# Attention stage of a Mamba and cross-attention kernel on one core: batches pipelined, o in four column tiles, scores in two row tiles

### What does this kernel compute?

```python
h = concat([silu(cond @ pre_w1) @ pre_w2, x])          # 4 batches, 64 + 512 rows, 256 channels
for l in range(4):
    h = h + mamba_block(rmsnorm(h, norm_w[l]), ...)    # not touched
x = rmsnorm(h, final_norm_w)[:, 64:, :]                # 4 x 512 x 256
xn, yn = layernorm(x, ln1), layernorm(ctx, ln2)        # ctx: 4 x 64 x 192
q = (xn @ Wq).heads(16)                                # 16 heads of 16 channels
k, v = split((yn @ Wkv).heads(16))                     # 64 keys per batch
o = softmax(q @ k.T * 16 ** -0.5) @ v
x = x + (o @ Wproj + bproj)
x = x + (gelu(layernorm(x, ln3) @ W1 + b1) @ W2 + b2)  # hidden 1024
```

### Which lines change?

Only `attention_block` changes. The loops over batches are written out in Python. In batch b the front of batch b+1 and the tail of batch b-1 (variance and scaling of its third norm, all of its MLP) are issued between the query tiles of b, and result halves between the o and projection matmuls of b. `x1`, `qT`, `aT`, `xr` get two buffers; the front has its own `sqf`, `rsf`, `xmf` and PSUM bank `pf`, the end its own `sqo`, `rso`, `xmo` and bank `po`. The front of batch 0 is issued between the steps of the context norm. `kblk` and `vblk` (keys and values spread with zeros) are built once for all batches, by VectorE and ScalarE out of PSUM, not per batch by GpSimd.

The scores of a query tile were two matmuls with 128 input rows and 512 columns; now they are four with 64 input rows and 256 columns, on partitions 0 to 63 and 64 to 127. o was, per group of 128 channels, four accumulating matmuls with 128 output partitions; now it is four with 32 output partitions each, beside one another in `po`.

```diff
             def scores(b, t):
...
                 for g in range(G):
-                    mm = nc.tensor.matmul(sc[:, g * GH:(g + 1) * GH, :].rearrange("p h k -> p (h k)"),
-                                          qT[:, g, t * P:t * P + P], kblk[:, g].rearrange("p h k -> p (h k)"),
-                                          start=True, stop=True)
+                    for r in range(2):
+                        part = slice(HALF_P * r, HALF_P * r + HALF_P)
+                        at = GH * r + RH * g
+                        mm = nc.tensor.matmul(sc[:, at:at + RH, :].rearrange("p h k -> p (h k)"),
+                                              qT[b % 2][part, g, t * P:t * P + P],
+                                              kblk[part, g, b].rearrange("p h k -> p (h k)"),
+                                              start=True, stop=True)
                 mm.then_inc(sc_mm, 1)
...
-                for g in range(G):
-                    project(b, f"o{g}", [(vblk[:, g, P * j:P * j + P], aT[:, g * PG + j, :]) for j in range(PG)])
+            def heads(b, g):
...
+                for j in range(PG):
+                    mm = nc.tensor.matmul(po[W * j:W * j + W], vblk[:, b, g, j, :], aT[b % 2][:, pair_at(g, j), :],
+                                          start=True, stop=True)
+                mm.then_inc(o_mm, 1)
...
+            ctx_mean()
+            ms(0)
+            ctx_var()
+            pe.wait_ge(w_in, 128)
+            mean1(0)
+            keys()
+            values()
+            var1(0)
+            query(0, 0)
+            query(0, 1)
...
+            for b in range(B):
+                behind, ahead = b > 0, b + 1 < B        # the calls (b - 1) run if behind, (b + 1) if ahead
                 scores(b, 0)
+                    var3(b - 1)
+                    ms(b + 1)
                 scores(b, 1)
+                    hidden(b - 1, 0, 1)
+                scores(b, 2)
+                    mean1(b + 1)
+                    hidden(b - 1, 2)
                 turn(b, 0)
+                    hidden(b - 1, 3)
+                scores(b, 3)
                 turn(b, 1)
+                    hidden(b - 1, 4)
+                    var1(b + 1)
+                    hidden(b - 1, 5)
                 turn(b, 2)
+                    hidden(b - 1, 6, 7)
                 turn(b, 3)
+                    query(b + 1, 0)
+                    result(b - 1, 0, 0)
+                heads(b, 0)
+                    query(b + 1, 1)
+                    result(b - 1, 0, 1)
+                heads(b, 1)
+                    result(b - 1, 1, 0)
+                project(b, 0)
+                    result(b - 1, 1, 1)
+                project(b, 1)
+                mean3(b)
+            var3(B - 1)
             hidden(B - 1, *range(KH))
...
         @block.scalar
...
             for b in range(B):
+                    rstd3(b - 1)
+                exps(b, 0)
+                    shift3(b - 1)
+                    rstd1(b + 1)
+                exps(b, 1)
+                unload(b, 0)
+                    square2(b + 1)
+                exps(b, 2)
+                unload(b, 1)
+                    rstd2(b + 1)
+                    shift1(b + 1)
+                exps(b, 3)
+                unload(b, 2)
+                unload(b, 3)
+                    query_out(b + 1, 0)
+                    gelu(b - 1)
+                heads_out(b, 0)
+                    query_out(b + 1, 1)
+                heads_out(b, 1)
+                    square1(b + 2)
+                square3(b)
...
         @block.vector
...
             for b in range(B):
                 softmax_shift(b, 0)
+                    scale3(b - 1)
                 softmax_shift(b, 1)
+                    scale1(b + 1)
+                    hidden_out(b - 1, 0)
                 normalise(b, 0)
+                    hidden_out(b - 1, 1)
                 softmax_shift(b, 2)
+                    centre1(b + 1)
+                    hidden_out(b - 1, 2)
                 normalise(b, 1)
+                    hidden_out(b - 1, 3)
                 softmax_shift(b, 3)
+                    hidden_out(b - 1, 4)
                 normalise(b, 2)
+                    scale2(b + 1)
+                    hidden_out(b - 1, 5)
                 normalise(b, 3)
+                    hidden_out(b - 1, 6, 7)
+                    result_out(b - 1, 0)
+                residual(b, 0)
+                    result_out(b - 1, 1)
+                residual(b, 1)
+                centre3(b)
```

More of the change, by code:

```diff
@@ L892, in attention_block @@
         crs = sb("crs", [PC, CT])
[L893 to L901, removed]
+        kmask = sb("kmask", [P, RH, PRE])
+        kblk = sb("kblk", [P, G, B, RH, PRE])
+        vblk = sb("vblk", [P, B, G, PG, W])
+        sqf = sb("sqf", [P, KD, S])
+        rsf = sb("rsf", [P, S])
+        xmf = sb("xmf", [P, KD, S])
         xn = sb("xn_l1", [P, KD, S])
-        qT = sb("qT", [P, G, S])
+        x1 = [sb(f"x1_{p}", [P, KD, S]) for p in range(2)]
+        qT = [sb(f"qT{p}", [P, G, S]) for p in range(2)]
         ex = [sb(f"ex{p}", [P, HEADS, PRE]) for p in range(2)]
@@ L906, in attention_block @@
         den = [sb(f"den{p}", [P, HEADS]) for p in range(2)]
-        aT = sb("aT", [P, PAIRS, S])
+        aT = [sb(f"aT{p}", [P, PAIRS, S]) for p in range(2)]
         oT = sb("oT", [P, KD, S])
-        xr = sb("xr", [P, KD, S])
+        xr = [sb(f"xr{p}", [P, KD, S]) for p in range(2)]
+        sqo = sb("sqo", [P, KD, S])
+        rso = sb("rso", [P, S])
+        xmo = sb("xmo", [P, KD, S])
         xn3 = sb("xn3", [P, KD, S])
@@ L912, in attention_block @@
         res = sb("res", [P, KD, S])
-        pj = [psum(f"pj{p}", [P, BANK]) for p in range(2)]
+        pf = psum("pf", [P, BANK])
+        po = psum("po", [P, BANK])
         sc = psum("sc", [P, HEADS, PRE])
@@ L944, in attention_block @@
         aT_ok = sem("aT_ok")
[L945 to L989, removed]
+        o_mm = sem("o_mm")
+        o_out = sem("o_out")
+        p_mm = sem("p_mm")
+        xr_ok = sem("xr_ok")
+        mean3_mm = sem("mean3_mm")
+        xm3_ok = sem("xm3_ok")
+        sq3_ok = sem("sq3_ok")
+        var3_mm = sem("var3_mm")
+        rs3_ok = sem("rs3_ok")
+        xs3_ok = sem("xs3_ok")
+        xn3_ok = sem("xn3_ok")
+        hid_mm = sem("hid_mm")
+        hid_out = sem("hid_out")
+        gelu_ok = sem("gelu_ok")
+        res_mm = sem("res_mm")
+        res_out = sem("res_out")
+        stored = [sem(f"stored{j}") for j in range(KD)]
+        pair_at = lambda g, j: PG * (j // 2) + 2 * g + j % 2
+        x_of = lambda b: h[:, :, b, PRE:T]
         block = ctx.enter_context(nc.Block())
@@ L1008, in _ @@
+            for kd in range(KD):
+                sp.wait_ge(stored[kd], 16 * B)
         @block.gpsimd
         def _(pool):
[L1010 to L1023, removed]
-                for g in range(G):
[L1025 to L1039, removed]
@@ L1041, in _ @@
         @block.tensor
         def _(pe):
[L1043 to L1052, removed]
@@ L1070, in _, with mean_of @@
-            for b in range(B):
-                for odd in range(2):
[L1072 to L1080, removed]
-                return [(ones[:], t[:, k, :]) for k in range(KD)]
+            def mean_of(bank, t):
+                for k in range(KD):
+                    mm = nc.tensor.matmul(bank[:], ones[:], t[:, k, :], start=k == 0, stop=k == KD - 1)
+                return mm
@@ new lines, in ctx_mean, with ctx_var @@
+            def ctx_mean():
+                pe.wait_ge(c_in, 48)
+                pe.wait_ge(zeroed, 2)
+                for k in range(KC):
+                    mm = nc.tensor.matmul(mj[0][:, 0:CT], ones_c[:], cT[:, k, :], start=k == 0, stop=k == KC - 1)
+                mm.then_inc(c_mean_mm, 1)
+            def ctx_var():
+                pe.wait_ge(c_sq, 1)
+                for k in range(KC):
+                    mm = nc.tensor.matmul(mj[1][:, 0:CT], ones_c[:], cq[:, k, :], start=k == 0, stop=k == KC - 1)
+                mm.then_inc(c_var_mm, 1)
@@ new lines, in keys, with values @@
+            def keys():
+                pe.wait_ge(c_norm, KC)
+                for g in range(G):
+                    for k in range(KC):
+                        mm = nc.tensor.matmul(mj[g][:, 0:CT], wkv_s[:, k, g * P:g * P + P], cT[:, k, :],
+                                              start=k == 0, stop=k == KC - 1)
+                    mm.then_inc(k_mm, 1)
+            def values():
+                w = wkv_s[:, :, D:2 * D].rearrange("p k (j two c) -> p k j two c", two=2, c=HD)
+                for odd in range(2):
+                    for b in range(B):
+                        o = po[HALF_P * odd:HALF_P * odd + HALF_P, P * b:P * b + P]
+                        for k in range(KC):
+                            mm = nc.tensor.matmul(o, cT[:, k, b * PRE:b * PRE + PRE], w[:, k, :, odd, :],
+                                                  start=k == 0, stop=k == KC - 1)
+                mm.then_inc(v_mm, 1)
```

(264 more changed lines are left out.)

328 lines of the change are left out of this document (160 added, 168 removed).

### Where does the old version spend its time?

One profiled execution on the slowest core, in us unless ns is written; L12 is line 12 of the kernel. 1 busy time (PEld: TensorE's weight loads), 2 busy tenths in 40 slices (PEclk: granted clock), 3 DMA queues, 4 the chain that ended last, 5 costly groups with the idle time before them and its releaser, 6 DMA issues. The chain is left out here.

```text
span 2693.8 us, 23841 instructions
## 1 busy us (share of the span) xinstructions
PE 2272.1 (84%) x6064; PEld 1140.1 (42%) x6064; DVE 2207.8 (82%) x1284; ACT 1627.0 (60%) x2653; POOL 1902.5 (71%) x1215
## 2 busy tenths in 40 slices
PE   6688989898889898989898989898989765577877
PEld 4444444444444444444444444444444322233333
DVE  1899999899999998999999989999999995233442
ACT  5676767676766766676667676767586631232332
POOL 0779898889897989797979797979898984000000
PEclk9799899999998999999999999999999887688998
DMA  3334343444433434444444344343434331000000
GB/s 106 143 135 144 133 149 138 155 141 141 149 134 132 149 134 158 141 141 149 140 142 137 109 179 142 138 151 138 143 136 146 137 144 57 0 0 8 8 8 8
DMA packets 89030, 319.50 MB, mean 119 GB/s; under 512 B 14720, under 2 KB 19264, under 8 KB 88896
## 3 DMA queue, kind: packets, MB, share of 16 engines
q1 hardware_dynamic: 86256, 318.23, 33.7%
q10 hardware_dynamic: 2640, 0.06, 0.1%
HBM read 314.97 MB, written 3.28 MB: 118 GB/s over the span
## 5 line engine op out<-in xcount | busy, mean ns | idle before, releaser
L378 POOL TENSOR_TENSOR st<-st,Cs 128x1152 f32<-128x1152 f32 x512 | 1346.2, 2629 | 330.9 <-DVE st L825 329.7
L825 DVE TENSOR_TENSOR_SCAN st<-dA,ps 128x1152 f32<-128x1152 f32 x512 | 1306.9, 2552 | 57.0 <-DVE ps L815 10.7
L469 PE MATMUL ps<-st,ident 128*128 128x512 f32 x2048 | 1110.6, 657 | 190.7 <-POOL st L378 104.9
L657 ACT ACTIVATE dA<-dt,nega 128x575 f32<-128x575 f32 x1024 | 761.9, 766 | 74.9 <-DVE st L825 72.9
L815 DVE TENSOR_TENSOR ps<-ps,Bs 128x1152 f32<-128x1152 f32 x512 | 699.3, 1366 | 74.4 <-issue 21.5
L469 PEld LDWEIGHTS ps<-st,ident 128*128 128x128 f32 x2048 | 385.5, 203 | 608.1 <-issue 310.3
L459 PE MATMUL ps<-xn,w_in 128*128 128x288 f32 x1024 | 309.2, 429 | 19.9 <-ACT sz L560 12.8
L459 PEld LDWEIGHTS ps<-xn,w_in 128*128 128x128 f32 x1024 | 200.0, 199 | 188.2 <-issue 52.6
L427 PE MATMUL ps<-wexp,conv_diag 128*128 128x288 f32 x992 | 259.8, 405 | 0.0
L344 POOL TENSOR_TENSOR y_tail<-y_tail,st 128x128 f32<-128x128 f32 x512 | 233.5, 456 | 0.1
L427 PEld LDWEIGHTS ps<-wexp,conv_diag 128*128 128x128 f32 x992 | 188.2, 190 | 96.9 <-issue 43.0
(11 more groups left out here) (133 smaller groups left out, 1935.4 us busy)
## 6 DMA issues: line engine op xcount, KB each, us to landing
Bs<-bc_rows SPq DMA_DIRECT2D x256, 576.0 KB, 4.1
Cs<-bc_rows SPq DMA_DIRECT2D x256, 576.0 KB, 3.7
w_in<-in_w_dram SPq DMA_DIRECT2D x4, 1024.0 KB, 5.0
w_out<-out_w_dram SPq DMA_DIRECT2D x4, 512.0 KB, 3.7
w_s<-w_dram SPq DMA_DIRECT2D x2, 1024.0 KB, 9.4
outT_dram<-res SPq DMA_DIRECT2D x8, 256.0 KB, 2.0
h<-xT_dram SPq DMA_DIRECT2D x2, 768.0 KB, 9.0
bc_rows<-rstd SPq DMA_DIRECT2D x16, 72.0 KB, 1.6
```

Of the source, the lines that this page charges most:

```text
L378: nc.gpsimd.tensor_tensor(t[:], t[:], row, ALU.mult).then_inc(c_mul, 1)
L469: mm = nc.tensor.matmul(y_ps[:, lo:lo + MAIN], ident[:], st[s % SLOTS][:, e, 0:MAIN], start=n == 0, stop=n == NS - 1)
L657: a = nc.scalar.activation(dA[s % SLOTS][:, e, 1:T], dt[p][:, et, 1:T], ACT.Exp, scale=nega[:, et * NS + n:et * NS + n + 1])
L825: nc.vector.tensor_tensor_scan(st[s % SLOTS][:].rearrange("p e t -> p (e t)"), dA[s % SLOTS][:].rearrange("p e t -> p (e t)"), dbu, 0.0, A ...
```

### What were the times without the change?

| what | value |
|---|---|
| measured time, median of 3 | 2697.36 us |
| profiled execution: its time, its span | 2695.55 us, 2693.8 us |
| span, busy PE / DVE / ACT / POOL | 2272.1 / 2207.8 / 1627.0 / 1902.5 us |
| 2270 to 2694 us (attention), busy PE / DVE / ACT / POOL | 305.38 / 145.14 / 114.75 / 18.75 us |
| granted clock of TensorE in 20 us pieces, 2270 to 2370 us | 0.58, 0.59, 0.64, 0.70, 0.59 |
| the same, 2370 to 2694 us | 0.74 to 1.00 |

### What was predicted before the run?

TensorE was taken to bound the attention stage. First scores at 2314, batch 0 55, three batches of 68 and a 43 us tail gave 2616 us of span, 2618 us of time; range 2588 to 2652.

### What happened to the run time?

Faster: a run takes 3.0% less time than it did.

The changed kernel takes 2614.94 us (2614.44 to 2616.83) against 2696.64 us: a ratio of 0.9696, 95% interval 0.9685 to 0.9708, or 82 us less. The prediction was 2618 us. The profiled execution is the one of 2616.83 us.

A forecast was written before the change was run, and what follows sets the result against it.

The forecast's parts named there:

- TensorE bounds a batch with 60 us of work, and 29 us are waits and lower clock: Attention batches before the change: of 88.8 us each, about 60 us TensorE work at full clock, about 29 us waiting or lower clock.
- First scores at 2314 us: Start of attention: front 0 between the context norm's steps takes 12 us off the 47.8 us from first context matmul.
- Batch 0 in 55 us: First attention batch: estimated at 55 us, having no MLP beside it and a low clock.
- 68 us for a batch with an MLP beside it: Batches 1 to 3: 68 us each, against 88.8 us per batch before, with some 51 us of work left.
- The walk through the programs: Stepping through three in-order engine programs with old durations: stalls at third variance, last softmax tile and GELU; 68 us per batch.
- A tail of 43 us: After the last batch's last mean: 42.6 us before, left alone by the change, so 43 us.
- Tiles worth 8.4 us per batch, and 2650 us without them: o and scores: side-by-side tiles save 5 and 3.4 us per batch at full clock; without them about 2650 us.
- The strongest way to end slower, engines locked together at over 95 us per batch: Attention batches: fixed orders make engines wait for each other, over 95 us against 88.8; 2708 us at 98; slower 0.03.

### Why the prediction came out close, and which step missed

The time was forecast at 2618 us and measured at 2614.94 us, 82 us less than before. The main cause is the pipeline: with both kinds of tiles undone and the pipeline kept, the kernel took 2632.8 us, 64 of the 82 us. That kernel also keeps the loops written out and the keys and values spread once instead of per batch. Neither was undone alone; in the kernel before, no wait of TensorE ended on GpSimd, which did the spreading. Two parts of the pipeline were undone alone. With the next batch's front put back behind the last mean, the kernel took 2664.9 us, 50 us more: that front is a string of small steps through three engines, and it stood on the path 23.9 us per batch. With batch 0's front put back behind the context norm it took 2632.4 us, 17.5 us more. These parts were each measured with the rest of the change in place and are not to be added up. The place of the MLP was not tried alone.

The total came out closer than its parts, and that was luck: errors of 5 and 6 us offset each other, as the points show. By the trace:

- **TensorE bounds a batch with 60 us of work, and 29 us are waits and lower clock.** The mechanism held. From the first scores to the last mean of batch 3, TensorE before was busy 241.4 us and waited 83.4. The pipeline without tiles leaves 227.7 and 49.6 us: 33.8 us less waiting, and 13.7 us less busy for the same matmuls; the mean granted clock of the four batches rose from 0.73, 0.90, 0.90 and 0.90 to 0.87, 0.93, 0.91 and 0.95.
- **First scores at 2314 us.** They came at 2312.3 us. The gain from the first context matmul on was 15.8 us, not 12; a start that was 1.7 us later took part of it back.
- **Batch 0 in 55 us.** It took 49.8 us, 5 us less. Its granted clock was 0.79 on average, against 0.73 before; how the 5 us divide between clock and waits is open.
- **68 us for a batch with an MLP beside it.** Batches 1 to 3 took 70.6, 75.0 and 64.6 us, 210.2 together against 204. The walk through the programs foresaw the wait for GELU, and at full clock its sum was good: with that gap filled by throwaway matmuls, batches 1 and 2 took 67.7 us each. Its two terms were not. The forecast had some 51 us of work and so 17 us of waits; at a granted clock of 1.00 TensorE was busy 58.4 us, 3.4 of them throwaway, so the work is 55 us and the waits are 12.7. What it left out is that 4 us of idle TensorE cost more than themselves. In batches 1 and 2 the four matmuls behind the gap took 6.6 us instead of 3.4, and with all three gaps filled 7.4 us went there. The whole kernel was 11.6 us faster; the rest of what the batches gained was nearly all in batch 2 ahead of its gap, and its cause is open. Two errors, batch 0 and this one, offset each other in the sum.
- **A tail of 43 us.** It took 42.5 us.
- **Tiles worth 8.4 us per batch, and 2650 us without them.** This is the step that missed. Without tiles the kernel took 2632.8 us, so they bring 17.9 us in all, 4.5 per batch. They do run side by side, and as matmuls they save what was forecast: 28.9 to 8.6 us for o, 31.3 to 19.1 us for the scores, 8.1 us per batch. But TensorE's busy time fell by only 23.4 us, as other matmuls took 6.3 us longer, and its waits grew by 6.1 us. With o alone put back to whole matmuls the waits are the same as in the changed kernel (55.6 and 55.7 us), so the added waits go with the row tiles of the scores. In the old order part of the saving was lost to the clock: o in four tiles took 14.3 us at the 1.2 GHz level instead of 8.6, and the tiles alone brought 21.5 of the 36.1 us that o and the scores saved. The forecast counted saved matmuls as saved time at a fixed clock and with fixed waits.
- **The strongest way to end slower, engines locked together at over 95 us per batch,** did not occur; the longest batch took 75.0 us.

By the sums of their instructions' busy time, four column tiles made o 3.4 times as fast (28.9 / 8.6) and two row tiles made the scores 1.6 times as fast (31.3 / 19.1). The Trainium skill, TensorE: Matmul & The Clock Gate, Part 3: Packing small matmuls — row/col tiling, gives 2.38 times for three column tiles and 3.07 times for four row tiles. No run here has three column tiles or four row tiles, so those figures are not tested; the 3.4 for four column tiles lies above both.

### What carries over to other kernels?

Look in the chain of waits for short steps that pass from engine to engine, such as a norm. If another batch has work for TensorE, issue it between those steps, even in engines that run strictly in order; here that brought far more than making single matmuls cheaper. When TensorE work is saved, ask what clock the neighbours will run at: of the 32.5 us that the tiles took off o and the scores in the pipeline, 17.9 came back as time; the rest went into neighbours that took longer and into waits. Behind every TensorE wait of a few microseconds, compare the first matmuls with the same ones later; if they take double, work in the gap, even useless work, is worth a try.

### What was not expected of the hardware?

- Adding matmuls made the kernel faster. Twelve throwaway matmuls, 3.42 us in each of three gaps of 4 us, took 11.6 us off, 7.4 of them right behind the gaps. TensorE's busy time in the batches fell from 204.3 to 202.7 us, although the fillers are in it. The granted clock of batches 1 and 2 rose from 0.95 and 0.89 to 1.00.
- The same program's batches differ with the clock: batches 1 and 2 run the same instructions, but took 70.6 and 75.0 us in the changed kernel, at granted clocks of 0.95 and 0.89. In batch 2 even q ahead of the gap ran at 0.55. In the kernel with only batch 0's front moved, batch 2 took 70.6 us, its gap unfilled. Why the clock fell where it did in batch 2 is open.
- Tiled matmuls do not escape the lower clock: four column tiles at once took 1047 ns per instruction on average in the old order, where o begins at the 1.2 GHz level, and 607 ns in the pipeline.
